# Layer 1: off a query strip's own row of blocks, bias and maximum in one matmul through a 64-row selection, from streamed tables

## What was changed

A bias over a pair of blocks depends on a sum of distances, so that in a fixed pair of rows of blocks only 15 different sums occur in each direction. A table `steps` holds for each of the 12 distances between rows of blocks the 60 lines of values (two directions, each as rounded part and rest), and four more lines are the rows of the maximum. One matmul with the selection `sel` as weights lays bias and maximum together. The column block in which query and key block stand in the same column isn't covered by it: two matmuls of 64 columns (`cen_hi`, `cen_lo`) add it. In the strip's own row of blocks the three matmuls of before stay. The tables are streamed from DRAM into four slots, six strips of tables per query strip, with the rows of the maximum copied into each. The keys go in row order, and the order of the matmuls in `scores` is another. The tables are built between the layers.

```diff
+    row = np.arange(BT)
+    shift, group = row % CLASSES, row // CLASSES
+    kh, kw = np.arange(BT) // BW, np.arange(BT) % BW
+    sel = np.zeros((BT, 2, HG, BT))
+    for sign in range(2):
+        h = BW - 1 - kh if sign else kh
+        left, right = CLASSES - 1 - (h + kw), h + BW - 1 - kw
+        for r in range(PICK_AT):
+            sel[r, sign] = (shift[r] == (left if group[r] < 2 else right)) * 1.0
+        for j in range(HG):
+            sel[PICK_AT + j, sign, j] = 1.0
+    sel = np.concatenate([sel, sel]).reshape(128, 2 * HG * BT)
+    part = np.where(row < PICK_AT, group, 4)
+    line_mask = np.tile(part[:, None] == np.arange(4)[None, :], (2, 1)) * 1.0
...
+            for k in range(2 * FAR_STRIPS):
+                sp.wait_ge(step_built, 2 * k + 3)
+                sp.dma_start(scr["steps"][k], steps[0:BT, k].rearrange("p s t -> p (s t)")).then_inc(steps_kept, 16)
+            sp.wait_ge(steps_kept, 2 * FAR_STRIPS * 16)
...
+            for k in range(2 * FAR_STRIPS):
+                d = k - FAR_STRIPS if k < FAR_STRIPS else k - FAR_STRIPS + 1
+                up = 1 if d > 0 else -1
+                for side, line_t, first in ((0, back_hi, 65 - 8 * d if d > 0 else 72 + 8 * d),
+                                            (NB, forth_hi, 8 * d + 56 - 55 if d > 0 else -8 * d + 56 - 62)):
+                    h_step = up if side == 0 else -up
+                    src = bass.AP(line_t[:].tensor, line_t[:].offset + first, [lane(line_t), [BW, NB - 1], [h_step, BW], [1, BW]])
+                    nc.vector.tensor_copy(block_rows(steps[:, k, side:side + NB - 1, :]), src).then_inc(step_built, 1)
...
-            if t < 21:
-                return [(t // 3, t % 3 * 2 + h) for h in range(2)]
-            if t < 24:
-                return [((t - 21) * 2 + h, NB - 1) for h in range(2)]
-            return [(NB - 1, NB - 1)] * 2
+            return [divmod(min(2 * t + h, NB * NB - 1), NB) for h in range(2)]
+
+        def far_strips(n):
+
+            return [kh for kh in range(NB) if kh != n % NB]
+
+        def last_pair(kh):
+
+            t = (kh * NB + NB - 1) // 2
+            return 2 * t + 1 if t < 24 else NP - 1
+
+        strip_done = lambda q: (q // FAR_STRIPS) * 98 + 2 * last_pair(far_strips(q // FAR_STRIPS)[q % FAR_STRIPS]) + 2
+
+        steps_at, rows_at = {}, {}
+        for q in range(N * FAR_STRIPS):
+            begin = -AHEAD
+            if q >= TS:
+                n_then, kh_then = (q - TS) // FAR_STRIPS, far_strips((q - TS) // FAR_STRIPS)[(q - TS) % FAR_STRIPS]
+                begin = n_then * NP + last_pair(kh_then) + 2
+            steps_at.setdefault(begin, []).append(q)
+            rows_at.setdefault(max(begin, q // FAR_STRIPS * NP - LEAD + 4), []).append(q)
...
+            def load_steps(q):
+                n, slot = q // FAR_STRIPS, q % TS
+                d = far_strips(n)[q % FAR_STRIPS] - n % NB
+                t = scr["steps"][d + FAR_STRIPS if d < 0 else d + FAR_STRIPS - 1]
+                if q >= TS:
+                    sp.wait_ge(exp_ready, strip_done(q - TS))
+                for e in range(2):
+                    src = bass.AP(t.tensor, t.offset, [[NR * BT, PICK_AT], [BT, NB], [1, CH]])
+                    sp.dma_start(steps[e * BT:e * BT + PICK_AT, slot, :, :], src).then_inc(steps_in[slot], 16)
...
+            def load_rows(q):
+                n, slot = q // FAR_STRIPS, q % TS
+                sp.wait_ge(rows_copied, n + 1)
+                if q >= TS:
+                    sp.wait_ge(exp_ready, strip_done(q - TS))
+                for e in range(2):
+                    src = rows[n % 2][e * BT:e * BT + HG, :].unsqueeze(1).broadcast_to([HG, NB, CH])
+                    sp.dma_start(steps[e * BT + PICK_AT:e * BT + BT, slot, :, :], src).then_inc(steps_in[slot], 16)
...
-            def bias(unit, table, start):
+            def of_unit(unit):
+
                 n, i, e = unit // 98, unit // 2 % NP, unit % 2
-                kb = key_blocks(min(i // 2, 24))
-                if start:
-                    emptied(pe, unit)
-                halves(bank_of(unit), e, lambda part, h: id64[part, :],
-                       lambda part, h: table[part, n % NB - kb[h][0] + NB - 1, NB - 1 - kb[h][1]:2 * NB - 1 - kb[h][1], :], start)
+                return n, i, slice(e * BT, e * BT + BT), key_blocks(min(i // 2, 24)), heads_of(i)[e]
+
+            def term(unit, h, cols, lhs, rhs, start=False):
+
+                return nc.tensor.matmul(ps[h * BT:(h + 1) * BT, bank_of(unit), cols], lhs, rhs,
+                                        start=start, stop=True, skip_group_check=not start)
+
+            every = slice(0, CH)
+
+            def near_bias(unit, h, table, start):
+                n, i, part, kb, heads = of_unit(unit)
+                kw = kb[h][1]
+                return term(unit, h, every, id64[part, :], table[part, NB - 1 - kw:2 * NB - 1 - kw, :], start)
+
+            def lay(unit):
+
+                n, i, part, kb, heads = of_unit(unit)
+                emptied(pe, unit)
+                for h in range(2):
+                    kh, kw = kb[h]
+                    if kh == n % NB:
+                        near_bias(unit, h, w["mid_hi"], True)
+                        continue
+                    q = n * FAR_STRIPS + far_strips(n).index(kh)
+                    if unit % 2 == 0:
+                        pe.wait_ge(steps_in[q % TS], (q // TS + 1) * 64)
+                    term(unit, h, every, w["sel"][part, int(kh < n % NB), heads[h], :], steps[part, q % TS, NB - 1 - kw, :], True)
+
+            def rest(unit):
+
+                n, i, part, kb, heads = of_unit(unit)
+                for table in (w["cen_hi"], w["cen_lo"]):
+                    for h in range(2):
+                        kh, kw = kb[h]
+                        if kh != n % NB:
+                            term(unit, h, slice(kw * BT, kw * BT + BT), id64[part, :], table[part, n % NB - kh + NB - 1, :])
+                for h in range(2):
+                    if kb[h][0] == n % NB:
+                        near_bias(unit, h, w["mid_lo"], False)
+                for h in range(2):
+                    if kb[h][0] == n % NB:
+                        if unit % 2 == 0:
+                            pe.wait_ge(rows_copied, n + 1)
+                        term(unit, h, every, pick_row[part, heads[h], :], rows[n % 2][part, :])
 
             def query_key(unit):
-                n, i, e = unit // 98, unit // 2 % NP, unit % 2
-                kb, heads = key_blocks(min(i // 2, 24)), heads_of(i)[e]
-                halves(bank_of(unit), e,
-                       lambda part, h: ks[n // NB % NG][part, heads[h] // 2, token0(*kb[h]):token0(*kb[h]) + BT],
-                       lambda part, h: qs[n % XB][part, heads[h] // 2, :], False)
-
-            def maximum(unit):
-                n, i, e = unit // 98, unit // 2 % NP, unit % 2
-                heads = heads_of(i)[e]
-                if i == 0 and e == 0:
-                    pe.wait_ge(rows_copied, n + 1)
-                halves(bank_of(unit), e, lambda part, h: pick_row[part, heads[h], :],
-                       lambda part, h: rows[n % 2][part, :], False).then_inc(exp_ready, 1)
+                n, i, part, kb, heads = of_unit(unit)
+                for h in range(2):
+                    last = term(unit, h, every, ks[n // NB % NG][part, heads[h] // 2, token0(*kb[h]):token0(*kb[h]) + BT],
+                                qs[n % XB][part, heads[h] // 2, :])
+                last.then_inc(exp_ready, 1)
 
             def scores(ep, mp):
 
                 a_unit, b_unit = 2 * ep, 2 * ep + 1
-                bias(a_unit, w["high"], True)
+                lay(a_unit)
                 if ep:
                     query_key(b_unit - 2)
-                bias(a_unit, w["low"], False)
-                if ep:
-                    maximum(b_unit - 2)
-                query_key(a_unit)
+                rest(a_unit)
                 if mp <= N * NP:
                     max_unit(2 * mp - 1)
-                maximum(a_unit)
-                bias(b_unit, w["high"], True)
+                query_key(a_unit)
+                lay(b_unit)
                 if mp < N * NP:
                     max_unit(2 * mp)
-                bias(b_unit, w["low"], False)
+                rest(b_unit)
...
-                        bias, tile = w["high"][:, kc - c + NB - 1, 0:NB, :], 12 + e
+                        bias, tile = w["last_bias"][:, kc - c + NB - 1, :, :], 12 + e
...
-        w["high"], w["low"] = keep(whole, "high", [128, NR, NR, BT], F16), keep(whole, "low", [128, NR, NR, BT], F16)
+        w["mid_hi"], w["mid_lo"] = keep(whole, "mid_hi", [128, NR, BT], F16), keep(whole, "mid_lo", [128, NR, BT], F16)
+        w["cen_hi"], w["cen_lo"] = keep(whole, "cen_hi", [128, NR, BT], F16), keep(whole, "cen_lo", [128, NR, BT], F16)
+        w["last_bias"] = keep(whole, "last_bias", [128, NR, NB, BT], F16)
+        w["sel"] = keep(whole, "sel", [128, 2, HG, BT], F16)
```

(111 more changed lines are left out.)

10 lines of the change are left out of this document (8 added, 2 removed).

## What the kernel has to compute

```python
q, k, v = proj(wq, bq), proj(wk, bk), proj(wv, bv)      # 8 heads of 16
scores = jnp.einsum('bhqd,bhkd->bhqk', q, k) / jnp.sqrt(jnp.float32(d_k))
dist = jnp.abs(hh[:, None] - hh[None, :]) + jnp.abs(ww[:, None] - ww[None, :])
scores = scores + spatial_bias[:, 0][dist][None, None]
attn = jax.nn.softmax(scores, axis=-1)
ctx = jnp.einsum('bhqk,bhkd->bhqd', attn, v)
resid = ctx.transpose(0, 2, 1, 3).reshape(B, S, d_model) @ wo + bo + x_seq
out = layernorm(resid) * ln_gamma + ln_beta
```

## Baseline

| | |
|---|---|
| time, median of three | 10041.35 us |
| span of the profiled execution | 10044.2 us |
| mean granted TensorE clock | 0.965 |
| PE (matmul) busy | 9542.9 us, 95% |
| DVE (VectorE) busy | 7183.2 us, 72% |
| ACT (ScalarE) busy | 5664.3 us, 56% |
| each of the four score matmuls and the maximum's, 64 x 448, line 1025 | x21952, 349 to 354 ns |
| DMA | 322.43 MB, mean 32 GB/s |

### Its profile

The page is one execution under the profiler, slowest core; times in us unless marked ns, Lnnn a source line. Parts: engine busy times, 40 slices in busy tenths (PEclk is TensorE's granted clock), DMA queues, the critical chain, the costliest instruction groups (busy, mean ns, idle before and its releaser), DMA issues.

```text
span 10044.2 us, 345663 instructions
## 1 busy us (share of the span) xinstructions
PE 9542.9 (95%) x139439; PEld 4582.1 (46%) x139439; DVE 7183.2 (72%) x24597; ACT 5664.3 (56%) x11880; POOL 958.8 (10%) x849
## 2 busy tenths in 40 slices
PE   7878874999999999999999999999999999999998
PEld 4444442444444444444444444444444444444444
DVE  3555544777777777777777777777777777777774
ACT  1111111666666666666666666666666666666665
POOL 0221222001100110001000100011001000110001
PEclk8888885999999999999999999999999999999999
DMA  3333333001100110011000100011001100110000
GB/s 67 85 88 86 90 77 79 8 12 35 28 18 10 29 36 18 9 31 33 20 9 25 39 20 10 21 34 29 9 20 34 30 11 14 35 34 10 10 13 15
DMA packets 431034, 322.43 MB, mean 32 GB/s; under 512 B 61827, under 2 KB 422756, under 8 KB 428516
## 3 DMA queue, kind: packets, MB, share of 16 engines
q1 hardware_dynamic: 429024, 299.60, 12.0%
q10 hardware_dynamic: 448, 1.28, 0.1%
HBM read 195.53 MB, written 105.21 MB: 30 GB/s over the span
## 4 chain that ended last, share of the span: by engine, by line
PE 78%; ACT 2%; SPq 1%; issue 1%; DMA 1%; POOL 1%; DVE 0%; ACTq 0%; POOLq 0%; DVEq 0%
PE l_ps L1025 52%; PE l_ps L1103 23%; ACT p L1210 1%; PE l_ps L1118 1%; ACT near L1210 1%; PE l_ps L1134 1%; ACT rows L1202 1%; PE l_ps L1135 1%; PE l_ps L1121 0%; SPq L910 0%; SPq L849 0%; POOL res L997 0%; DMA stacks_scratch<-parts 0%; PE l_ps L1115 0%; SPq L856 0%
## 5 line engine op out<-in xcount | busy, mean ns | idle before, releaser
L1252 DVE CUSTOM_DVE_ANT_0 summed<-l_ps,pair_bias 128x448 f16<-128x448 f32 x9408 | 5375.7, 620 | 1753.3 <-PE l_ps L1025 1737.9
L1210 ACT ACTIVATE p<-l_ps 128x448 f32<-128x448 f32 x6401 | 3129.1, 543 | 1743.4 <-PE l_ps L1025 1738.1
L1025 PE MATMUL l_ps<-ks,qs 64*64 64x448 f16 x21952 | 3923.8, 354 | 26.4 <-DMA qs<-stacks_scratch 24.7
L1025 PE MATMUL l_ps<-high,id 64*64 64x448 f16 x21952 | 3924.4, 354 | 22.7 <-ACT p L1210 2.0
L1025 PE MATMUL l_ps<-qs,ks 64*64 64x448 f16 x21952 | 3920.3, 354 | 0.2 <-issue 0.2
L1025 PE MATMUL l_ps<-low,id 64*64 64x448 f16 x21952 | 3901.2, 352 | 0.4 <-issue 0.4
L1025 PE MATMUL l_ps<-rows,pick_row 64*64 64x448 f16 x21952 | 3871.2, 349 | 0.0
L1210 ACT ACTIVATE near<-l_ps 128x448 f32<-128x448 f32 x4575 | 2249.6, 543 | 881.5 <-PE l_ps L1025 878.9
L1025 PEld LDWEIGHTS l_ps<-high,id 64*64 64x64 f16 x21952 | 1203.9, 106 | 1447.4 <-issue 978.8
L1025 PEld LDWEIGHTS l_ps<-ks,qs 64*64 64x64 f16 x21952 | 1203.3, 106 | 870.5 <-DVE partial L1252 559.4
L1025 PEld LDWEIGHTS l_ps<-qs,ks 64*64 64x64 f16 x21952 | 1205.7, 106 | 394.1 <-issue 0.7
(11 more groups left out here) (151 smaller groups left out, 5435.5 us busy)
## 6 DMA issues: line engine op xcount, KB each, us to landing
stacks_scratch<-parts SPq DMA_DIRECT2D x448, 112.0 KB
x<-in_x SPq DMA_DIRECT2D x16, 1568.0 KB
ks<-stacks_scratch SPq DMA_DIRECT2D x32, 784.0 KB, 9.5
qs<-stacks_scratch SPq DMA_DIRECT2D x224, 112.0 KB, 2.8
recip<-inverse_scratch SPq DMA_DIRECT2D x448, 56.0 KB, 2.0
h_scratch<-x SPq DMA_DIRECT2D x8, 1568.0 KB
w_scratch<-x SPq DMA_DIRECT2D x8, 1568.0 KB
mh<-h_scratch SPq DMA_DIRECT2D x64, 196.0 KB
```

Source lines behind the costliest of these rows:

```text
L1025: last = nc.tensor.matmul(ps[h * BT:(h + 1) * BT, bank, 0:CH], lhs(part, h), rhs(part, h), start=start, stop=True, skip_group_check=not start)
L1210: nc.scalar.activation(p[unit % PB][:], ps[:, bank_of(unit), 0:CH], ACT.Exp).then_inc(exp_done, 1)
L1252: nc.vector.tensor_tensor_reduce(summed[unit % 2][:], ps[:, AB + unit % MAXIMA, 0:CH], bias.rearrange("p s t -> p (s t)"), 1.0, LOWEST, AL ...
```

## Forecast, written ahead of the run

The prediction took VectorE's maxima to set layer 1's pace. It summed 10,041 - 170 (gaps) - 220 (side matmuls, projections, strip turns) + 30 (tables) to about 9,680 us, range 9,450 to 9,900.

## On the chip

New time over old: 0.9768, so faster.

The changed kernel takes 9809.85 us (median of four, 9807.75 to 9818.76) beside 10044.73 us (10040.65 to 10049.83) for the kernel before: ratio 0.9768, 95% interval 0.9754 to 0.9782. It is 235 us faster, inside the forecast range and 130 us behind the forecast itself.

What follows compares the result with a forecast made beforehand.

Steps and rivals of the forecast that it cites:

- The saved columns mostly became waiting: TensorE in layer 1's steady cycle: about 0.27 us saved per pair, most becoming waiting, since VectorE does the same eight reductions.
- The burst of value matmuls starts no earlier: Layer 1's burst of eight weighted-value matmuls: no earlier start, since the last maximum matmul still waits for VectorE and precedes it.
- The gap's term: VectorE's idle gap behind each burst: 0.14 us shorter, eleven gaps in each of 112 strips, 170 us saved.
- The forecast's way to a slower kernel: Short matmuls cannot hide 0.11 us weight loads, tables or maxima land late; each strip waits 2 us more: 10,300 us; slower 0.05.
- The step that missed: Streamed strips of tables: the forecast sum of about 9,680 us holds if they arrive in time.
- the second term: Side matmuls, projections and a strip's crowded turn, where TensorE is late: some 2 us more per strip, about 220 us saved.
- the tables' preparation: Building and storing the tables: adds about 30 us.
- The forecast's account of the cycle: Layer 1's cycle of 5.63 us: 8 x 0.544 = 4.35 us of VectorE reductions plus about 1.2 us idle behind the burst.

## Looking back

### Why the forecast held, and why the gain is 235 us and no more

**The main cause.** Layer 1 is paced by VectorE. For each maximum unit TensorE computes scores into a bank, and VectorE reduces them; it makes eight reductions 0.544 us apart and then idles while TensorE works through a burst of eight value matmuls and comes back to the maxima. The change shortened that idle gap from 1.19 to 0.98 us, because the first maximum matmul follows the burst after one wide round (matmuls of 448 columns side by side on the array, 0.2 us) instead of two. It issues the maximum earlier, and it has the columns saved that let TensorE keep up. 756 gaps of the new length, 0.21 us each, are 159 us of the gain. With the maximum put one round later in the changed kernel, all its columns still saved, it took 10061.3 us, beside 10046.2 us for the kernel before: the saved columns alone gain nothing. Of the 251 us that this cost, 147 are the restarts behind the bursts; the rest stands in less regular gaps, as that edit moved the maximum in every pair of units.

**The order alone isn't enough.** The kernel before, with the same matmul moved forward and nothing saved, gained only 43 us (10003.5 us): its cycle went from 5.63 to 5.54 us and stopped at TensorE's own work. With VectorE's reductions halved instead it stopped at the same 5.54 us. The new 5.43 us needs fewer columns and the earlier maximum together. The forecast didn't see how near TensorE's own limit lay.

**The saved columns mostly became waiting: right.** The forecast reckoned that the change saves about 0.27 us of TensorE per pair of units, and that most of it would end as waiting for VectorE. TensorE's wait before the maximum's weights went from 559.4 to 993.4 us. With VectorE's reductions halved in both kernels the change was worth 722 us (9896.7 against 9174.7 us), three times the 235 us.

**The burst of value matmuls starts no earlier: right.** It followed the last maximum's weights by 0.32 us before and by 0.31 us after.

**The gap's term came out near by two misses that cancel.** The forecast had 170 us from 1,232 gaps that are 0.14 us shorter; the trace has 159 us from 756 gaps that are 0.21 us shorter. That the sum agrees is luck. The four short matmuls were allowed for with some 0.05 us ahead of the maximum; in the trace they start at most 0.03 us apart and the maximum starts beside the first of them, their weight loads hidden. The forecast's way to a slower kernel, that they couldn't hide 0.11 us of load each, is refuted by that. The count was too high because the term took eleven regular cycles in every strip. While keys of the strip's own row of blocks are worked on, where the change leaves three matmuls for bias and maximum, two wide matmuls still stand ahead of the maximum and the gap grows, to 1.38 us in this cycle of the timeline after:

```profile
5017.53 0.38 PE L1190 MATMUL l_ps<-mid_hi,id 64*64 64x448 f16 x2
...
5017.75 0.35 PE L1157 MATMUL l_ps<-ks,qs 64*64 64x448 f16 x2
...
5017.93 0.35 PE L1190 MATMUL l_ps<-rows,pick_row 64*64 64x448 f16 x2
...
5018.34 0.62 DVE L1415 CUSTOM_DVE_ANT_0 summed<-l_ps,pair_bias 128x448 f16<-128x448 f32 x1 [1.38 <-PE l_ps L1157]
```

**The step that missed: what the streaming does to other transfers.** The forecast let the streamed tables cost nothing "if they arrive in time". They do arrive: no wait names them. But they put 1,344 large and 1,344 small transfers into SyncE's one queue (322 MB of traffic became 864 MB), and what stands behind them is late: TensorE stood up to 7.3 us for the next image's input, with VectorE idle up to 8.2 us, 85 us in fourteen stops. In one of these stops the granted clock was down to 0.50 as well, and the first matmuls behind it took 0.58 us instead of 0.35. With only those input loads issued earlier the kernel took 9722.9 us, 87 us less; with the large tables not streamed, 9743.7 us, 66 us less. The 87 us explain two thirds of the 130 us between forecast and measurement.

**The whole sum, by VectorE's idle time in the two traces.** The forecast took off 170 us for the regular gaps and 220 us for side matmuls and the turns of the strips, 390 us together. VectorE's gaps before its reductions, the stops over 3 us before the transposes left out, became 340 us shorter: 159 us in the regular gaps and some 181 us elsewhere, so that the second term was too large by about 40 us. The stops add 77 us, the later softmax sums 30 us, and the tables' preparation 9 us instead of the 30 of the forecast. This is an account of idle time and not an experiment; it comes to 224 of the 235 us. The forecast's account of the cycle, 4.35 us plus about 1.2 idle, is also 0.08 us short of the 5.63 us: it is seven starts 0.544 us apart, the last reduction's 0.62 us and the gap of 1.19 us.

The Trainium skill, DMA: Bandwidth & Descriptors, section "Issuing engines are not separate DMA queues", says that transfers of all issuing engines end up interleaved on the same 16 DMA engines, and that issuing from several engines saves only the issuing time, usually small beside the transfer. No run here shows the first half, as SyncE issues all of these transfers. On the second the trace has an exception: in front of one long stop SyncE spent 4.55 us on issuing the seven loads of the input, and the last of them landed 2.15 us after its issue. Moving the issue forward in one queue was enough for the 87 us; another issuing engine wasn't tried. The store of the sums, which the loads wait behind, isn't slower amid the stream: it lands after 1.6 us in the median before the change and 1.5 us after it (at most 3.6 and 3.1 us).

**The tables' preparation** was put at 30 us; the first reduction of layer 1 starts at 1689.8 us instead of 1680.7, so it delays layer 1 by 9 us.

### What to carry to other kernels

Where a fast engine is paced by a slower one through a few banks, ask which instruction restarts the slower one after each interruption, and count what stands ahead of it: here one wide round more, 0.2 us behind each burst and further gaps elsewhere, took the whole gain of 235 us away. Then see how far the other engine's own cycle lies below; it was 0.09 us a cycle here, and the order alone won 43 us. And when a new stream goes into a queue that is in program order, look at the loads that stand behind it, not only at the stream's own arrival.

### What the runs showed of the hardware

A maximum matmul can start ahead of an older matmul for the other half of the array, but its reader starts only when the older one is through. In the cycle shown above, at 5017 us, the maximum starts at 5017.75 and would be through at 5018.10; VectorE starts at 5018.34, 0.06 us after the end of the matmul of `rows` (5017.93 + 0.35), which stands ahead of it in the program. In the cycles without it VectorE starts 0.39 us after the maximum: of the restarts of the changed kernel after more than 0.5 us of idle time, 1,059 have 0.39 us between the two starts and 179 have 0.59. The Trainium skill, TensorE: Matmul & The Clock Gate, section "The mechanism", calls matmuls monotone in the program's order in start and in end: the trace agrees for the end, as the semaphores show it, and its records have starts out of order.

VectorE's reduction from PSUM repeats every 0.544 us for 448 columns and every 0.316 us for 224 (4005.39 to 4005.71 and the following starts), which is 1.02 ns per column and about 0.09 us fixed; the 0.62 and 0.39 us of the records overlap.

The granted TensorE clock fell to 0.50, the level of 1.2 GHz, in a stop in which TensorE stood idle for 6.89 us, and was 1.00 before it and again from 5434 us on. A matmul of 448 columns took 0.58 us at the lower level and 0.35 at the upper.
